# Pairwise products on eight cores: one DRAM region per transfer, loads on one queue, 2 MB stores from the fifth pair on

**Trace summary.** One profiled execution on the slowest core, in us unless ns is written; L12 is line 12 of the kernel. 1 busy time (PEld: TensorE's weight loads), 2 busy tenths in 40 slices (PEclk: granted clock), 3 DMA queues, 4 the chain that ended last, 5 costly groups with the idle time before them and its releaser, 6 DMA issues.

```text
span 62.7 us, 329 instructions; the slowest of 8 cores (58.7 to 62.7 us)
## 1 busy us (share of the span) xinstructions
PE 4.0 (6%) x128; PEld 3.6 (6%) x128; DVE 35.5 (57%) x19; POOL 0.2 (0%) x4
## 2 busy tenths in 40 slices
PE   0000502970000000000000000000000000000000
PEld 0000402960000000000000000000000000000000
DVE  0000299999999999999999999994000000000000
POOL 1000000000000000000000000000000000000000
DMA  0699829999999999999999999999999999999920
GB/s 0 128 175 247 346 95 319 274 189 170 246 277 299 355 355 350 340 371 350 334 334 376 355 329 345 371 360 340 350 371 350 334 340 350 381 355 355 366 120 10
DMA packets 4241, 18.37 MB, mean 293 GB/s; under 512 B 400, under 2 KB 1296, under 8 KB 2448
## 3 DMA queue, kind: packets, MB, share of 16 engines
q1 hardware_dynamic: 3808, 17.43, 87.2%
q10 hardware_dynamic: 432, 0.92, 4.5%
HBM read 1.57 MB, written 16.78 MB: 293 GB/s over the span
## 4 chain that ended last, share of the span: by engine, by line
DVE 53%; DMA 11%; DVEq 4%; issue 0%
DVE products_sb L110 53%; DMA b_sb<-B 11%; DVEq L44 4%; DVEq L120 0%
## 5 line engine op out<-in xcount | busy, mean ns | idle before, releaser
L110 DVE TENSOR_TENSOR products_sb<-ps_proj,b_sb 128x2048 f32<-128x2048 f32 (+2 forms) x19 | 35.5, 1942 | 7.5 <-DMA b_sb<-B 7.5
L98 PE MATMUL ps_proj<-aw 64*64 64x64 f32 x128 | 4.0, 314 | 9.7 <-DMA aw<-AW 9.7
L98 PEld LDWEIGHTS ps_proj<-aw 64*64 64x64 f32 x128 | 3.6, 220 | 9.9 <-DMA aw<-AW 9.9
L135 POOL MEMSET const-bfloat16-1.0<- 128x1 bf16 x1 | 0.1, 101 | 0.0
L135 POOL MEMSET const-uint8-127<- 128x1 uint8 x1 | 0.1, 101 | 0.0
L135 POOL MEMSET const-float32-0.0<- 128x1 f32 x1 | 0.1, 98 | 0.2 <-issue 0.2
L135 POOL MEMSET const-float32-1.0<- 128x1 f32 x1 | 0.1, 98 | 0.0
## 6 DMA issues: line engine op xcount, KB each, us to landing
products<-products_sb SPq DMA_DIRECT2D x14, 1024.0 KB, 15.1
products<-products_sb SPq DMA_DIRECT2D x3, 512.0 KB, 7.4
aw<-AW ACTq DMA_DIRECT2D x1, 512.0 KB, 9.1
products<-products_sb SPq DMA_DIRECT2D x2, 256.0 KB, 3.6
aw<-AW SPq DMA_DIRECT2D x1, 320.0 KB, 9.0
b_sb<-B ACTq DMA_DIRECT2D x1, 256.0 KB, 7.2
aw<-AW SPq DMA_DIRECT2D x1, 192.0 KB, 5.9
b_sb<-B ACTq DMA_DIRECT2D x1, 128.0 KB, 6.6
```

Source lines behind the costliest of these rows:

```text
L98: last = nc.tensor.matmul(ps_proj[half * ROWS:(half + 1) * ROWS, q, h, k * E:(k + 1) * E], aw[rows, j, 0:ROWS], aw[rows, j, ROWS:ROWS + E] ...
L110: nc.vector.tensor_tensor(products[:, GROUPS[q][k], :, columns].rearrange("p h (g e) -> p h g e", e=E), proj.to_broadcast([P, 2, len(gs), ...
L135: nc = bacc.Bacc("TRN2", target_bir_lowering=False, num_devices=CORES)
```

**Timings so far.**

| | us |
|---|---|
| median of 3 runs (lowest to highest) | 63.3 (63.24 to 63.83) |
| span of the profiled execution, slowest core (all cores) | 62.7 (58.7 to 62.7) |
| VectorE busy | 35.5 |
| TensorE busy | 4.0 |

**Reference program.**

```python
# A, B: (512, 32, 64) f32, W: (32, 64, 64) f32
proj = jnp.einsum('bfe,fde->bfd', inputs_A, W)
p = proj[:, :, None, :] * inputs_B[:, None, :, :]
return p.reshape(B_, F_ * F_, E_)
```

**Modification.** The inputs and the output are laid out so that each transfer has a contiguous region of DRAM. The loads are four, all issued by SyncE in the order of their use: `head` (the operands of pair 0 and 4 of 16 field columns of B, 1.5 KB for each partition), the other 12 of B (3 KB), the operands of pairs 1 to 3 (1.5 KB), those of pairs 4 to 15 (6 KB). Pair 0 is made in two pieces (4 and 12 fields), pair 1 in one. Each piece's two members lie side by side, so that a partition's share of a store is one row: 2 KB and 6 KB for pair 0, 8 KB for pairs 1 to 3, and 16 KB for each of six stores that take two pairs. ScalarE issues the stores. The projection groups become pairs 0, 1 to 3, 4 to 7 and 8 to 15. The host reassembles the output.

```diff
-    AW_LOADS = (range(0, 3), range(3, 8), range(8, PAIRS))
-    GROUPS = (range(0, 1), range(1, 3), range(3, 8), range(8, PAIRS))
-    GROUP_LOAD = (0, 0, 1, 2)
-    B_PARTS = (range(0, 4), range(4, 8), range(8, G))
-    PIECES = [B_PARTS, (range(0, G // 2), range(G // 2, G))] + [(range(0, G),)] * (PAIRS - 2)
-    ORDER = [(j, gs) for j in range(PAIRS) for gs in PIECES[j]]
+PIECES = [(0, 0, HEAD_G), (0, HEAD_G, G)] + [(j, 0, G) for j in range(1, PAIRS)]
+STORES = [1, 2, 3, 4, 5, 7, 9, 11, 13, 15, 17]
+GROUPS = (range(0, 1), range(1, 4), range(4, 8), range(8, 16))
+def piece_spans():
+    spans, at = [], 0
+    for _, g0, g1 in PIECES:
+        spans.append((at, at + 2 * (g1 - g0) * E))
+        at = spans[-1][1]
+    return spans
...
         @block.sync
         def _(sp):
-            load_aw(sp, 0)
-            load_b(sp, 1)
-            load_aw(sp, 1)
-            for n, (j, gs) in enumerate(ORDER):
-                columns = slice(gs.start * E, gs.stop * E)
-                sp.wait_ge(products_ready, n + 1)
-                sp.dma_start(out[j, :, :, columns], products[:, j, :, columns]).then_inc(stored, 16)
-            sp.wait_ge(stored, 16 * len(ORDER))
+            in_head = AW + HEAD_G * E
+            sp.dma_start(head_sb[:, 0:in_head], head[:, :]).then_inc(head_loaded, 16)
+            sp.dma_start(head_sb[:, in_head:], b_rest[:, :]).then_inc(b_rest_loaded, 16)
+            sp.dma_start(aw_sb[:, 0:NEAR, :], aw_near[:, :, :]).then_inc(aw_near_loaded, 16)
+            sp.dma_start(aw_sb[:, NEAR:, :], aw_far[:, :, :]).then_inc(aw_far_loaded, 16)
+            sp.wait_ge(stored, 16 * len(STORES))
 
         @block.scalar
         def _(act):
-            load_b(act, 0)
-            load_b(act, 2)
-            load_aw(act, 2)
+            for first, end in zip([0] + STORES, STORES):
+                a, z = SPANS[first][0], SPANS[end - 1][1]
+                act.wait_ge(products_ready, end)
+                place = out[a * P:z * P].rearrange("(p c) -> p c", p=P)
+                act.dma_start(place, products[:, a:z]).then_inc(stored, 16)
...
                 nc.vector.tensor_tensor(
-                    products[:, GROUPS[q][k], :, columns].rearrange("p h (g e) -> p h g e", e=E),
-                    proj.to_broadcast([P, 2, len(gs), E]), b.to_broadcast([P, 2, len(gs), E]),
+                    products[:, a:z].rearrange("p (h g e) -> p h g e", h=2, e=E),
+                    proj.to_broadcast(shape), b.to_broadcast(shape),
                     ALU.mult).then_inc(products_ready, 1)
```

More of the change, by code:

```diff
@@ L49, in sem @@
             return ctx.enter_context(nc.semaphore(name))
-        aw = sb("aw", [P, PAIRS, ROWS + E])
-        b_sb = sb("b_sb", [P, G * E])
-        products = sb("products_sb", [P, PAIRS, 2, G * E])
+        head_sb = sb("head_sb", [P, AW + G * E])
+        aw_sb = sb("aw_sb", [P, PAIRS - 1, AW])
+        products = sb("products_sb", [P, SPANS[-1][1]])
         ps_proj = ctx.enter_context(nc.psum_tensor("ps_proj", [P, len(GROUPS), 2, PSUM_BANK], F32))
-        aw_loaded = [sem(f"aw_loaded{i}") for i in range(len(AW_LOADS))]
-        b_loaded = [sem(f"b_loaded{i}") for i in range(len(B_PARTS))]
+        head_loaded = sem("head_loaded")
+        b_rest_loaded = sem("b_rest_loaded")
+        aw_near_loaded = sem("aw_near_loaded")
+        aw_far_loaded = sem("aw_far_loaded")
         proj_ready = sem("proj_ready")
@@ L96, in _ @@
                         rows = slice(h * E, (h + 1) * E)
-                        for half in range(HALVES):
+                        if j == 0:
+                            a, w = head_sb[rows, 0:ROWS], head_sb[rows, ROWS:AW]
+                        else:
+                            a, w = aw_sb[rows, j - 1, 0:ROWS], aw_sb[rows, j - 1, ROWS:AW]
+                        for half in range(P // ROWS):
                             last = nc.tensor.matmul(
                                 ps_proj[half * ROWS:(half + 1) * ROWS, q, h, k * E:(k + 1) * E],
-                                aw[rows, j, 0:ROWS], aw[rows, j, ROWS:ROWS + E], start=True, stop=True)
+                                a, w, start=True, stop=True)
                 last.then_inc(proj_ready, 1)
@@ L117, in _ @@
                 for k, j in enumerate(pairs):
[L118 to L121, removed]
+                    while n < len(PIECES) and PIECES[n][0] == j:
+                        if n == 0:
+                            dve.wait_ge(head_loaded, 16)
+                        elif n == 1:
+                            dve.wait_ge(b_rest_loaded, 16)
+                        multiply(n, q, k)
+                        n += 1
 def kernel(r_inputs_A, r_inputs_B, L0_rec_W):
@@ L129 @@
     A, B, W = np.asarray(r_inputs_A), np.asarray(r_inputs_B), np.asarray(L0_rec_W)
-    batch, F, E = A.shape
-    rows, pairs = batch // CORES, F // 2
-    halves = P // rows
-    G = F // halves
+    batch, F, _ = A.shape
+    near = len(GROUPS[1])
+    spans = piece_spans()
     nc = bacc.Bacc("TRN2", target_bir_lowering=False, num_devices=CORES)
-    AW_dram = nc.dram_tensor("AW", (P, pairs, rows + E), F32, kind="ExternalInput").ap()
-    B_dram = nc.dram_tensor("B", (P, G * E), F32, kind="ExternalInput").ap()
@@ L138 @@
-    out_dram = nc.dram_tensor("products", (pairs, P, 2, G * E), F32, kind="ExternalOutput").ap()
-    projected_pairwise_products(nc, AW_dram, B_dram, out_dram)
-    W_cols = W.reshape(pairs, 2, E, E).transpose(1, 3, 0, 2).reshape(P, pairs, E)
+    head = nc.dram_tensor("head", (P, ROWS + E + HEAD_G * E), F32, kind="ExternalInput").ap()
+    b_rest = nc.dram_tensor("b_rest", (P, (G - HEAD_G) * E), F32, kind="ExternalInput").ap()
+    aw_near = nc.dram_tensor("aw_near", (P, near, ROWS + E), F32, kind="ExternalInput").ap()
@@ L143 @@
+    aw_far = nc.dram_tensor("aw_far", (P, PAIRS - 1 - near, ROWS + E), F32, kind="ExternalInput").ap()
+    out = nc.dram_tensor("products", (P * spans[-1][1],), F32, kind="ExternalOutput").ap()
+    projected_pairwise_products(nc, head, b_rest, aw_near, aw_far, out)
+    W_cols = W.reshape(PAIRS, 2, E, E).transpose(1, 3, 0, 2).reshape(P, PAIRS, E)
     arrays = []
     for c in range(CORES):
-        A_core, B_core = A[c * rows:(c + 1) * rows], B[c * rows:(c + 1) * rows]
-        A_cols = A_core.reshape(rows, pairs, 2, E).transpose(2, 3, 1, 0).reshape(P, pairs, rows)
@@ L147 @@
-        arrays.append({"AW": np.ascontiguousarray(np.concatenate([A_cols, W_cols], axis=2)),
-                       "B": np.ascontiguousarray(B_core.reshape(rows, halves, G * E).transpose(1, 0, 2)
-                                                 .reshape(P, G * E))})
-    results = run_bass_kernel_spmd(nc, arrays, core_ids=list(range(CORES))).results
-    return np.concatenate([r["products"].reshape(pairs, halves, rows, 2, G, E).transpose(2, 0, 3, 1, 4, 5)
-                           .reshape(rows, F * F, E) for r in results], axis=0)
+        A_core, B_core = A[c * ROWS:(c + 1) * ROWS], B[c * ROWS:(c + 1) * ROWS]
@@ new lines @@
+        A_cols = A_core.reshape(ROWS, PAIRS, 2, E).transpose(2, 3, 1, 0).reshape(P, PAIRS, ROWS)
+        AW = np.concatenate([A_cols, W_cols], axis=2)
+        B_rows = B_core.reshape(ROWS, 2, G * E).transpose(1, 0, 2).reshape(P, G * E)
+        arrays.append({
+            "head": np.ascontiguousarray(np.concatenate([AW[:, 0], B_rows[:, :HEAD_G * E]], axis=1)),
+            "b_rest": np.ascontiguousarray(B_rows[:, HEAD_G * E:]),
+            "aw_near": np.ascontiguousarray(AW[:, 1:1 + near]),
+            "aw_far": np.ascontiguousarray(AW[:, 1 + near:])})
@@ new lines @@
+    results = run_bass_kernel_spmd(nc, arrays, core_ids=list(range(CORES))).results
+    y = np.empty((CORES, ROWS, PAIRS, 2, 2, G, E), dtype=np.float32)
+    for c, r in enumerate(results):
+        flat = np.asarray(r["products"]).reshape(-1)
+        for first, end in zip([0] + STORES, STORES):
+            start, stop = spans[first][0], spans[end - 1][1]
+            rows = flat[start * P:stop * P].reshape(P, stop - start)
+            for (j, g0, g1), (a, z) in zip(PIECES[first:end], spans[first:end]):
+                y[c, :, j, :, :, g0:g1] = (rows[:, a - start:z - start]
+                                           .reshape(2, ROWS, 2, g1 - g0, E).transpose(1, 2, 0, 3, 4))
```

31 lines of the change are left out of this document (22 added, 9 removed).

**After the run.** The edit saved 4.4% of the run time.

| | before | after |
|---|---|---|
| median, us (lowest to highest) | 63.42 (63.24 to 63.83) | 60.56 (60.28 to 60.99) |
| after / before (95% interval) | | 0.956 (0.949 to 0.963) |
| profiled execution: span of the slowest core, us (all cores) | 62.7 (58.7 to 62.7) | 59.2 (56.6 to 59.2) |

On another chip the changed kernel was measured again: 60.58 us against 63.49, ratio 0.954 (0.948 to 0.960). The times count the device time of an execution. The span of the slowest core is shorter: the profiled execution after took 60.99 us and its span is 59.2. A ratio leaves out the slow executions of a kernel (with the loads alone two of four, 62.63 and 62.94 us beside 60.51 and 60.93) and a median does not, and the profiles of the loads alone and of the loads on two queues are of slow ones.

A forecast was written before the change was run, and what follows sets the result against it. Transfers were taken as the bound: full engines from 10 us move 16.52 MB at 353 GB/s to 56.8 us; 2.5 us at the end, 0.6 from span to median and up to 0.5 of gap give 60.4 us, between 58.7 and 62.4.

The forecast's parts named there:

- largest term: 8 to 20 us: stores of pairs 0 and 1 in short rows lose 4.2 us; longer rows recover most.
- What bounds the kernel: Whole kernel: transfers, not arithmetic; when DMA engines become full, their rate until then, and 16.78 MB at steady rate.
- early loss: 8 to 20 us: 2768 KB moved where 353 GB/s gives 4236; the missing 1468 KB are worth 4.2 us.
- The earlier start: Kernel start: head loaded first and alone lands near 5.2 us, VectorE begins at 6.0 instead of 7.47; 1.5 us gained.
- The sum: From 10 us, 16.52 MB at 353 GB/s reach 56.8 us; additions give 59.3, then 59.9, then 60.4 us.
- The tail: End of the kernel: 1840 KB in 7.7 us, worth 5.2, costs 2.5 us above the steady rate and stays.
- The rival of 61.8 us: Early stretch: something other than row size limits the rate, leaving only 1.5 us gained: 61.8 us; no separate chance given.
- The wait ahead of the first 2 MB store: Before the first 2 MB store: it waits for two products (4.6 us), a short gap adding up to 0.5 us.
- The way to slower: Steady stretch: 2 MB stores with 16 KB rows lose 10% on 12.6 MB, giving 64.3 us; chance of slower 0.07.

**Why the time was forecast well, and why its largest term had the wrong cause.**

The main cause of the measured gain (63.42 to 60.56 us): in the kernel before, the stores of pairs 0 and 1, which go out in rows of 1 and 2 KB at a pitch of 4 KB (each row starts 4 KB after the last), held the DMA engines at 248 GB/s on average in 12 to 16 us while the engines were fully busy; after the change they move 398 GB/s there. These 604 KB are half of the 1178 KB that a core is ahead at 24 us. The other half is 462 KB from an earlier start, before 12 us, and 112 KB in 16 to 24 us. At 353 GB/s, 1178 KB are 3.3 us; the mean spans of the two profiled executions differ by 3.1 us and the median times by 2.86 us.

Two parts of the change mend the stretch, each without the other. One is that the four loads come out of four DRAM arrays: with loads and stores otherwise the same, four arrays in place of two took the kernel from 1.000 to 0.963 of the time before, and the stretch from 226 to 368 GB/s. The other is the contiguous region of each store: alone, with the arrays of before, it brought 0.976 and 369 GB/s.

- **What bounds the kernel: right.** The forecast took the end to be set by when the DMA engines fill up, by their rate until then, and by 16.78 MB at a steady 353 GB/s. After the change the cores still move 347 to 354 GB/s on average from 24 to 54 us. The Trainium skill, HBM Reference, section Specifications (TRN2), gives an effective 358 GB/s for each core, since two cores share one memory domain; all eight cores agree with it within 5% in their steady stretches (342 to 358 GB/s in 46 to 54 us), before and after.
- **The size of the early loss: right on the slowest core. Its cause: wrong.** The forecast read 1468 KB missing from 8 to 20 us on the slowest core and expected most of them back; that core moved 2768 KB before and the slowest one 4284 KB after, against 4236 at the steady rate. On the mean of the eight cores only 730 KB came back. And the forecast put the loss down to short rows. With the rows as short as before, the stretch ran at 369 GB/s when only the store regions became contiguous, and at 359 when only the loads were changed. Some 500 of the 1468 KB, moreover, were missing in 8 to 12 us, where the DMA share was 0.73: there the engines were in part idle and not slowed. What a row of 2 KB costs undisturbed is in the packet records of the traces: 84 ns, 24 GB/s for an engine, against 309 ns, 26.5 GB/s for the quickest tenth of the 8 KB packets after the change. Length is worth under a tenth; in the kernel before the change a tenth of the slowest core's 2 KB packets took over 245 ns.
- **The earlier start: mis-sized, in both directions.** The forecast had the first product at 6.0 us and 1.5 us of gain from it. It came at 3.9 us, but by 8 us a core had moved only 278 KB more, 0.8 us' worth. An early product did not mean an early store: the first store was issued at 4.6 us on the slowest core, and its first packet started at 7.9 us, while the loads landed until 9.2 us. With the loads in order on one queue, but from the arrays of before, all cores started their first product by 5.7 us and the kernel took 63.66 us against 63.49. With the new arrays on two queues the first product came as late as 7.6 us, and the time was 0.962 of before. The Trainium skill, DMA: Bandwidth & Descriptors, section Issuing engines are not separate DMA queues, says that transfers issued from several engines share the same 16 DMA engines; that agrees with one queue (0.952) and two (0.962) having overlapping intervals here.
- **The sum: close in part by luck, as misses cancelled.** A span of 59.8 us was forecast; the slowest spans of four executions were 58.5 to 59.2. To get from span to time 0.6 us was added, taken from a span and a median of different executions; in the profiled execution the time lies 1.8 us above the span (60.99 and 59.2), and 1.7 to 2.0 in every execution on record. By this the profiled execution of the kernel before (span 62.7) took an estimated 64.5 us, more than any of its timed ones (63.24 to 63.83), so its rows somewhat overstate the usual loss. Within the span, 16.52 MB were to be left at 10 us, and by the packet records 16.1 MB were, on the slowest core. The tail was to cost 2.5 us; that core moved 150 KB in its last 4.2 us, which at 353 GB/s is a cost of 3.8 us.
- **The rival of 61.8 us: its condition held, its time did not.** The forecast said that if something other than row size limited the early rate, only the 1.5 us of the earlier start would remain. Something else did limit it, but the same change removed that as well, through the arrays and the regions of the stores. That the gain came all the same is luck.
- **The wait ahead of the first 2 MB store: there, but not a cost.** After the change the rate falls to 326 GB/s in 16 to 20 us and is 395 in the next 4 us. With 1 MB stores throughout the dip goes, and the kernel was not faster: 0.965 of the time before, against 0.956 and 0.954.
- **The way to slower, 2 MB stores losing 10% in the steady stretch: not seen.** 347 GB/s on average in 46 to 54 us after, 352 before.

Shown is that the declared arrays change the speed of the same stores. That they do it by moving the output array to other addresses, and which addresses collide, is inferred: the trace has no addresses, and no run moved the output alone. Open too is why the cores differ: with the arrays and stores of before, core 7 moved 358 GB/s in 12 to 16 us where core 5 moved 189. How much the contiguous stores add once there are four arrays is not resolved: 0.954 with them, 0.963 and 0.952 without. And why 2 MB stores were about 0.6 us better than 1 MB stores is not shown.

**What to carry to other kernels.**

Where the DMA engines are busy and the rate is low, compare the quickest packets of a size with the slowest tenth of the same size before blaming the size of the rows: here 2 KB took 84 ns at the quickest and over 245 ns in the slowest tenth. Write each store to a contiguous region: here that kept 369 GB/s or more in the early stretch with either set of arrays. When a change declares other DRAM arrays, test that alone, with the same transfers out of the old set, before crediting the order or shape of the transfers.

**What the hardware showed that was not expected.**

- Two kernels with the same transfers and the same instructions, whose only difference is two or four input arrays of the same total size, differ by about 2 us (1.8 by their medians, 2.3 by their ratios to the kernel before on each one's chip). Three quarters of the difference arises after the inputs have landed, in stores with a 4 KB pitch: 226 against 368 GB/s in 12 to 16 us.
- In these two kernels stores at the same pitch are slow or fast at nearly the same DMA share (1.03 to 1.07), so the share does not tell a full engine from a held-up one; the GB/s beside it does.
- In the kernel before, the first product started anywhere from 4.6 to 8.2 us on the eight cores, and after the change from 3.7 to 4.4 us; the spans of the cores came together from 58.7 to 62.7 us to 56.6 to 59.2.
